# First layer of a two-layer transformer kernel as one fused program, expert rows in pages, and another order of score blocks in layer two

## The edit

The five programs of the first layer ahead of the routed experts become one, `layer_zero`. Attention units run in the same order, with 32 slots per batch for other work: in period p, attention is on batch p, the projections on batches p+1 and p+2, normalising, logits and choice of experts on batch p-1, and places, scatter and shared expert on batch p-2. All of this other work uses one PSUM bank (`misc`) in turn. Two periods without attention follow the last. Some work changes engines: the normalising and the modulation go from VectorE to ScalarE, the splitting of projections into bf16 parts to GpSimd. Attention output, normalised rows and their transposes stay in SBUF. Experts' rows get pages of 128 numbered batch by batch, with running counts. The experts' weights share SBUF with the buffers of attention and are loaded as these come free, most of them behind the last unit. In layer two the second set of score products is issued one by one between those of the first, in the order 1, 0, 3, 2, instead of in pairs.

```diff
-        projections(nc, mem, 0, x)
-        attention(nc, mem, 0)
-        after_attention(nc, mem, 0, x)
...
-        routing(nc, mem, 0)
-        spread_and_share(nc, mem, 0)
+        layer_zero(nc, mem)
         experts_any(nc, mem)
...
+def layer_zero(nc, mem):
...
+    TICKS = 32
+    LEAD = TICKS // 2
...
+        misc = c.enter_context(nc.psum_tensor("misc_l0", [P, 512], F32))
...
+        def projecting(p, t):
+            return (p + 2, t - LEAD) if t >= LEAD else (p + 1, t + LEAD)
...
+            # GpSimd, side_work(p, t): z = p - 2
+                if live(z) and 11 <= t < 11 + QB * K // 2:
...
+                    for n in (2 * (t - 11), 2 * (t - 11) + 1):
+                        g.indirect_dma_start(out=mem.xs_d[0:SLOTS[0] + 1, :],
...
+            # ScalarE, behind the units
+            evacuate(U - 1)
+            wait(stored, NST * B)
+            for n in range(BUSY):
+                load_second(n)
+            for n in range(E // 8):
+                load_first(n)
+            for p in (B, B + 1):
+                for t in range(TICKS):
+                    side_work(p, t)
...
+            # VectorE
+            for u in range(U):
+                if u % G == 0:
+                    work = side_work(u // G)
+                for s in range(QB):
+                    for j in range(4):
+                        if u + 2 < U:
+                            reduce_max((u + 2) * 16 + s * 4 + j)
+                        if s == 1 and u + 1 < U:
+                            split(u + 1, j)
+                        if s == 3 and j == 0 and u:
+                            finish(u - 1)
+                        for _ in range(2):
+                            next(work)
...
+            # TensorE
+            def take_bank(sem_, n):
+                if bank_free[0]:
+                    wait(*bank_free[0])
+                bank_free[0] = (sem_, n)
...
+                    if 3 <= t < 3 + HC:
+                        h = t - 3
+                        take_bank(g_r, HC * z + h + 1)
...
+                        wide(misc[:, :], lambda cc: up[:, cc, h * P:(h + 1) * P], lambda cc: hT_c[:, cc, :]).then_inc(g_ups, 1)
...
+            for u in range(U):
+                for s in range(QB):
...
+                    if ahead:
+                        max_scores(n)
+                    key_scores(g, 2)
+                    if ahead:
+                        max_scores(n + 1)
+                    key_scores(g, 3)
+                    side_work(u // G, t)
...
 def layer_one(nc, mem):
...
+        ORDER = (1, 0, 3, 2)
...
-                    key_scores(g, 1)
+                    key_scores(g, 2)
                     if ahead:
                         max_scores(n + 1)
+                    key_scores(g, 3)
                     side_work(u // G, u % G * QB + s)
                     if ahead:
                         max_scores(n + 2)
-                    if g + 1 < U * QB:
-                        key_scores(g + 1, 0)
+                    key_scores(g + 1, 0)
                     if ahead:
                         max_scores(n + 3)
+                    key_scores(g + 1, 1)
                     values(u, s)
```

More of the change, by code:

```diff
@@ L328, in projections @@
[L328 to L334, removed]
@@ new lines, in layer_zero @@
+        down = carve(HC * C).rearrange("p (h n) -> p h n", h=HC)
+        hid = carve(HC * S).rearrange("p (h n) -> p h n", h=HC)
+        negmax = sb("negmax", [P, 2, 4, QB])
+        mrest = sb("mrest", [16, P])
+        mparts = sb("mparts", [16, 2, 3, P], BF16)
+        rsum = sb("rsum", [P, QB, 4])
+        half = sb("half", [P, QB])
+        stats = sb("stats", [P, 2, QB, 6])
+        mv = sb("mv", [P, 2, QB, 2])
+        rstd = sb("rstd", [P, 2, QB])
+        nmr = sb("nmr", [P, 2, QB])
@@ new lines, in layer_zero @@
+        xn_c = sb("xn_c", [P, QB, C])
+        hT_c = sb("hT_c", [P, CC, S])
+        gates = sb("gates", [P, 3, C])
+        gate5 = sb("gate5", [P, C])
+        xb = sb("xb", [P, 2, QB, C])
+        hb = sb("hb", [P, 2, QB, C])
+        zrow = sb("zrow", [P, C])
+        ex = sb("ex", [P, QB, E])
+        sc = sb("sc", [P, QB, E])
+        bi = sb("bi", [P, QB, E + 4])
+        rep = sb("rep", [P, QB, E + 4])
+        hi = [sb(f"hi{n}", [P, QB * N, GS >> n]) for n in range(1, 4)]
+        lo = [sb(f"lo{n}", [P, QB * N, GS >> n]) for n in range(1, 4)]
@@ new lines, in layer_zero @@
+        mid = sb("mid", [P, QB * N, 2])
+        gsum = sb("gsum", [P, QB, N])
+        cmp = sb("cmp", [P, 2, QB, N, N])
+        lower = sb("lower", [P, N, N])
+        kept = sb("kept", [P, QB, N])
+        kth = sb("kth", [P, QB, 8])
+        selb = sb("selb", [P, QB, E], BF16)
+        cs = sb("cs", [P, 2, QB + 1, E], BF16)
+        ranks = sb("ranks", [P, QB * E + 2 * E])
+        pages_i = sb("pages_i", [P, 2 * E], I32)
+        pages = sb("pages", [P, 2, E])
+        new, sums = sb("new", [P, PAD + E]), [sb(f"sums{k}", [P, PAD + E]) for k in range(2)]
@@ new lines, in layer_zero @@
+        base = sb("base", [P, 1])
+        ends = sb("ends", [P, E])
+        begin = sb("begin", [P, E])
+        limit = sb("limit", [P, E])
+        old_off, new_off = sb("old_off", [P, E]), sb("new_off", [P, E])
+        last_end = sb("last_end", [P, E])
+        more = sb("more", [P, E])
+        shift = sb("shift", [P, QB, E])
+        slot = sb("slot", [P, QB, E])
+        idx = sb("idx", [P, QB, 8])
+        w = sb("w", [P, QB, E])
+        wsum = sb("wsum", [P, QB])
+        pick = sb("pick", [P, 2, K, E])
@@ L338, in _, with rows_of, cols @@
+        def projecting(p, t):
+            return (p + 2, t - LEAD) if t >= LEAD else (p + 1, t + LEAD)
+        def rows_of(tensor, b):
+            return tensor[b].rearrange("(i p) c -> p i c", p=P)
+        def cols(s):
+            return s * P, S
         @block.sync
         def _(sp):
[L340 to L362, removed]
@@ L393, in root @@
[L393 to L409, removed]
@@ L410, in _ @@
[L410 to L430, removed]
-                        root(b + 1)
-                else:
-                    if more:
-                        gather(b + 2, k, range(1))
-                    if not last:
-                        root(b + 1)
-                    if more:
-                        gather(b + 2, k, range(1, QB))
@@ L440, in _, with zero @@
-            batches(nc.gpsimd, body)
+            g = nc.gpsimd
+            TT = g.tensor_tensor
+            do = Chain(pool, pown)
+            g.memset(zrow[:, :], 0.0).then_inc(cleared, 1)
+            g.memset(half[:, :], -0.5).then_inc(cleared, 1)
+            for k in range(NBUF):
+                g.memset(ks[k][:, :], 1.0).then_inc(init, 1)
+            pool.wait_ge(cleared, 2)
+            def zero(n):
+                first, count = (0, FIRST) if n == 0 else (FIRST + (n - 1) * MORE, MORE)
+                rows = mem.xs_d[1 + first * P:1 + (first + count) * P, :].rearrange("(p r) c -> p r c", r=count)
+                g.dma_start(rows, zrow[:, :].unsqueeze(1).to_broadcast([P, count, C])).then_inc(zeroed, 16)
@@ new lines, in _, with mark, settled @@
+            TT, TS, STT = V.tensor_tensor, V.tensor_scalar, V.scalar_tensor_tensor
+            wait = v.wait_ge
+            marks = [0]
+            def mark(op):
+                marks[0] += 1
+                op.then_inc(own, 1)
+            def settled():
+                if marks[0]:
+                    wait(own, marks[0])
+            V.memset(vs[:, :, :, :], 0.0).then_inc(vset, 1)
+            wait(vset, 1)
+            for i in range(G):
+                V.memset(vs[:, :, i, D:D + 1], 1.0).then_inc(vset, 1)
@@ new lines, in _, with reduce_max @@
+            for cc in range(CC):
+                V.tensor_copy(wq[:, cc].rearrange("p (g d j) -> p g j d", j=4, d=D),
+                              mem.wq0[:, cc].rearrange("p (g j d) -> p g j d", j=4, d=D)).then_inc(wq_ok, 1)
+            def reduce_max(n):
+                u, s, j = n // 16, n // 4 % 4, n % 4
+                if n % 16 == 0 and u >= 2:
+                    wait(m_turned, u - 1)
+                wait(mx_done, n + 1)
+                V.tensor_reduce(negmax[:, u % 2, j, s:s + 1], side[:, n % 3, 0:(s + 1) * P], axis=AX.X, op=ALU.max, negate=True).then_inc(items, 1)
@@ new lines, in statistics, with choose @@
+            def statistics(which, src, done):
+                for i in range(QB):
+                    mark(V.bn_stats(stats[:, which, i, :], src[:, i, :]))
+                    yield
+                for i in range(QB):
+                    mark(V.bn_aggr(mv[:, which, i, :], stats[:, which, i, :]))
+                    yield
+                TS(mv[:, which, :, 1], mv[:, which, :, 1], EPS, None, ALU.add).then_inc(done, 1)
+                yield
+            def choose(b):
+                if b == 0:
+                    wait(cleared, 17)
+                wait(c_ex, b + 1)
+                mark(TS(ex[:, :, :], ex[:, :, :], 1.0, None, ALU.add))
+                yield
```

(142 more changed lines are left out.)

1669 lines of the change are left out of this document (594 added, 1075 removed).

## The computation

```python
h = _layernorm(x) * (1 + ca) + sa
x = x + ga * attn0(h)      # 16 query heads, 4 key heads, D=16, causal
h = _layernorm(x) * (1 + cb) + sb
x = x + gb * ffn0(h)       # 64 experts, 8 groups (4 kept), top 6; shared expert 256-512-256, relu squared
...                        # layer two: 32 query heads, 8 key heads, D=8, not causal, plus a memory read
...                        # layer two's experts: 32, 3 groups of 8 kept, top 4, at most 160 rows each

def _route(x2d, gate_w, gate_bias):
    scores = sigmoid(x2d @ gate_w.T); scores_b = scores + gate_bias
    grp_score = top_k(scores_b.reshape(T, 8, 8), 2)[0].sum(-1)   # keep the 4 best groups
    eidx = top_k(masked, 6)[1]
    w = scores[eidx] / (sum + 1e-20) * 2.5
routed = sum_e w[t, e] * relu2(h @ w1[e]) @ w2[e]
```

## The kernel as it stood

| what | value |
|---|---|
| median of 3 runs | 2949.03 us |
| profiled execution, own time | 2934.34 us |
| its span in the trace | 2932.9 us |
| mean granted TensorE clock | 0.833 |
| busy PE / DVE / ACT / POOL | 69% / 64% / 41% / 38% |
| DMA moved | 379.56 MB, 129 GB/s |
| HBM read / written | 193.42 / 199.28 MB |

### Its profile

One profiled execution on the slowest core, in us unless ns is written; L12 is line 12 of the kernel. 1 busy time (PEld: TensorE's weight loads), 2 busy tenths in 40 slices (PEclk: granted clock), 3 DMA queues, 4 the chain that ended last, 5 costly groups with the idle time before them and its releaser, 6 DMA issues. The chain is left out here.

```text
span 2932.9 us, 42820 instructions
## 1 busy us (share of the span) xinstructions
PE 2027.9 (69%) x12083; PEld 994.2 (34%) x12085; DVE 1880.8 (64%) x3855; ACT 1188.2 (41%) x2436; POOL 1122.9 (38%) x1194
## 2 busy tenths in 40 slices
PE   4758888732006749999255888888888888882590
PEld 2324444332003438888111222222222222221350
DVE  4747777578951215555244888888888897863464
ACT  0325545400001106666114675757575657660130
POOL 1111111141086750000453363747373825325480
PEclk7869999955557879999557999998989899996795
DMA  3734444468225537776236222322222312100587
GB/s 98 201 108 150 150 155 149 143 233 245 85 78 198 198 127 219 218 221 215 83 118 235 79 73 74 96 79 86 66 90 58 94 43 64 42 25 9 136 184 250
DMA packets 380203, 379.56 MB, mean 129 GB/s; under 512 B 96428, under 2 KB 346403, under 8 KB 380058
## 3 DMA queue, kind: packets, MB, share of 16 engines
q1 hardware_dynamic: 296746, 244.56, 27.5%
q0 software_dynamic: 45952, 111.76, 12.0%
q10 hardware_dynamic: 37360, 21.52, 2.7%
HBM read 193.42 MB, written 199.28 MB: 134 GB/s over the span
## 5 line engine op out<-in xcount | busy, mean ns | idle before, releaser
L2225 DVE TENSOR_REDUCE negmax_l<-side_l 128x1 f32<-128x512 f32 x1024 | 673.7, 682 | 198.5 <-PE side_l L2472 194.0
L2183 ACT ACTIVATE pt_l<-st_l 128x512 f32<-128x512 f32 x1024 | 547.0, 595 | 336.8 <-PE st_l L2483 330.5
L2472 PE MATMUL side_l<-ks_l,qs_l 48*128 48x512 bf16 x1024 | 365.3, 418 | 62.4 <-DVE negmax_l L2225 50.9
L2483 PE MATMUL st_l<-qs_l,ks_l 51*128 51x512 bf16 x1024 | 335.5, 411 | 63.3 <-DMA qs_l<-mparts_l 42.8
L2491 PE MATMUL pv_l<-pt_l,vb_l 128*32 128x512 f32 x2048 | 300.4, 661 | 11.9 <-ACT oT_l L2093 10.8
L840 DVE TENSOR_REDUCE negmax_b<-side_b 128x1 f32<-128x384 f32 (+3 forms) x512 | 229.0, 484 | 113.7 <-PE side_b L910 108.1
L826 ACT ACTIVATE pt_b<-st_b 128x1024 f32<-128x1024 f32 (+3 forms) x256 | 170.2, 703 | 223.4 <-PE st_b L922 221.5
L1974 POOL DMA_INDIRECT yk_l<-ys_d,gidx x192 | 190.2, 990 | 44.9 <-issue 40.5
L793 POOL DMA_DIRECT2D xs_d<-zero_b x128 | 69.1, 540 | 317.7 <-PE pv_b L929 310.4
L2472 PEld LDWEIGHTS side_l<-ks_l,qs_l 48*128 48x128 bf16 x1024 | 78.1, 96 | 325.0 <-DVE negmax_l L2225 201.7
L1691 DVE COPY xT_e<-ps_x_e 128x512 f32<-128x512 f32 x128 | 82.6, 687 | 161.4 <-PE ps_x_e L1648 161.4
(11 more groups left out here) (357 smaller groups left out, 4068.2 us busy)
## 6 DMA issues: line engine op xcount, KB each, us to landing
xs_d<-zero_b POOLq DMA_DIRECT2D x128, 256.0 KB, 3.5
xin_e<-xs_d SPq DMA_DIRECT2D x64, 512.0 KB, 4.2
ys_d<-y_e SPq DMA_DIRECT2D x64, 512.0 KB, 3.2
qs_b<-q_stack SPq DMA_DIRECT2D x32, 384.0 KB
qs_l<-q_stack SPq DMA_DIRECT2D x128, 96.0 KB
acc_d<-hb_l POOLq DMA_DIRECT2D x2, 4608.0 KB, 34.7
w_e<-in_L_ffn_w_experts ACTq DMA_DIRECT2D x16, 512.0 KB, 8.5
w_e<-in_L_ffn_w_experts ACTq DMA_DIRECT2D x8, 1024.0 KB, 9.5
```

Of the source, the lines that this page charges most:

```text
L2183: act(pt[:, s % 2, j, :], st[:, (g * 4 + j) % 3, :], ACT.Exp, scale=scale).then_inc(exp_done, 1)
L2225: V.tensor_reduce(negmax[:, u % 2, max_col(j), s:s + 1], side[:, n % 3, :], axis=AX.X, op=ALU.max, negate=True).then_inc(items, 1)
L2472: mm(side[:, n % 3, :], qs[k][r:r + RD, h, s * P:(s + 1) * P], ks[k][r:r + RD, :], start=True, stop=True).then_inc(mx_done, 1)
L2483: mm(st[:, n % 3, :], ks[k][r:r + KR, s * P:(s + 1) * P], qs[k][r:r + KR, h, :], start=True, stop=True).then_inc(st_done, 1)
```

## Measured

New time over old: 0.9732, so faster.

The changed kernel takes 2865.98 us (median of 4 runs, 2861.16 to 2869.77) against 2943.92 us of the kernel before beside it: ratio 0.9732, 95% interval 0.9699 to 0.9765. That is 78 us less; the forecast was 259 us less. The profiled execution of after has a span of 2864.1 us, 68.8 us less than before.

A forecast was written before the change was run, and what follows sets the result against it. The busiest engine of the fused loop, VectorE or TensorE, was taken to need about 645 us; with 125 us before and 75 us behind, experts start 245 us earlier, plus 15 us in layer two: 2690 us, between 2590 and 2810.

The forecast's parts named there:

- the stretch behind the loop: Layer one, after the fused loop: 75 us for the last two batches' routing, scatter and weight loads before the experts start.
- the loop: Layer one's fused attention loop: about 645 us, from VectorE's or TensorE's work at the fill of layer two's loop.
- the stretch ahead of it: Layer one, before the fused loop: 125 us for setup, one batch's projection and two units of maxima.
- That the middle stages would vanish under attention: Layer one, between attention and experts: laid under attention, they cost only the busiest engine's work; experts start 245 us earlier.
- The sums of busy time: Work in layer one's fused loop before allowing for fill: VectorE 509 us, TensorE 542 us.
- Layer two's order of score blocks: Layer two's loop: the new order of score blocks may fill TensorE better, given 15 us.
- The strongest way to lose: Fused loop: engines wait on the single PSUM bank, over 28 us per unit, loop 900 us, time near 2,970; slower 0.09.

## Looking back

### Why the prediction had the direction right and the size wrong

The kernel became 78 us faster where 259 us were forecast. The gain is the overlap of the first layer's stages: of the 68.8 us by which the two profiled executions differ, 66.1 us lie ahead of the first layer's experts. The forecast missed because three terms of its sum up to the experts' start were too small, by 179.7 us together: the stretch behind the loop by 97 us, the loop by 43.5 us and the stretch ahead of it by 39.2 us.

- **That the middle stages would vanish under attention.** Forecast: they cost only what the busiest engine of a fused loop has to do, and the experts start 245 us earlier. The overlap is there but is worth less. Before, seven batches' projections, attention and the stages behind it took about 91.7 + 360.9 + 516.0 = 968.6 us one after the other (the first figure is an estimate from the starts of the projections' stores); after, the loop and what follows it take 688.5 + 172.0 = 860.5 us. Of these 108 us, 42 are lost again ahead of attention: its first value product comes at 164.2 us, where the kernel before would have had it at 213.9 - 91.7 = 122.2 us without those seven projections.
- **The stretch behind the loop, 75 us forecast, measured 172.0 us: the step that failed most (97 us).** It was set as a lump for "routing, scatter and weight loads" and never followed through the programs in order. ScalarE starts 16 weight transfers of 512 KB behind its last unit and is held for 39.40 us; its copy of the ranks (the rows' places among those of their expert) stands behind them, and places, scatter and the last batch's norm behind that copy. With SyncE starting the same transfers the stretch took 143.8 us and the kernel 2840.69 us. So 28.2 of the 97 us are shown to be that. The rest is the chain of the last two batches, one after the other, with nothing to overlap: the first one's ranks, places and scatters (these from 910.66 us on), then the last one's norm, choice, ranks, places and 24 scatters (979.55 to 1014.4 us). The trace shows that chain; no run shortened it by itself, so its share of the miss stays open.
- **The stretch ahead of the loop, 125 us forecast, measured 164.2 us.** The first batch's stores stood beside a clearing transfer of 11264 KB; from 100 to 125 us no engine computed at all. With that transfer in eight pieces behind the start the first value product came at 128.7 us, so the 125 was about right for the chain alone; what it left out is a write that the change put there. The kernel before made the same zeros in 128 pieces, one after each block of attention. With the eight pieces the loop took 28.9 us longer, and the time was 2861.92 us. With each piece waiting for a block of the first batch's attention, and the weights started by SyncE, the first value product came at 127.5 us and the experts started 16.7 us earlier than with SyncE's weights alone; the kernel took 2828.78 us. So part of the clearing cost in both places where it was tried, both within the first batch's attention; spread over more of the loop it was not tried.
- **The loop, 645 us forecast, measured 688.5 us.** The sums of busy time came out (TensorE 542 us forecast, 539.75 measured; VectorE 509 and 493.77), in part by luck. TensorE's took attention at the clock of 1.00 that it had before; in the loop it was 0.90, and score products of 512 columns took 465 ns instead of 393. VectorE's left out the 79.23 us that it was busy before, from 50 to 200 us, with projections for the most part; most of that work went to other engines, and some 70 us of standing still came in (an estimate: what its instructions took beyond the shortest of their kind). What failed is the fill, the share of the time in which the busiest engines work, taken from the second layer's loop (0.83 and 0.79): here it is 0.79 and 0.72. No engine alone sets the loop: with the reductions over half of their columns VectorE had 74 us less work and the loop was 20 us shorter; with the shared expert's products halved TensorE had 24 us less and the loop was 18 us shorter; with five of GpSimd's elementwise operations on a quarter of their rows it was 27.8 us shorter. VectorE stands still while GpSimd runs such an operation (2540 ns for an instruction of 425 ns), a cost that the sum by engines couldn't hold. Three of the five had been VectorE's; the other two were GpSimd's before, but are now laid beside the choice of experts. What share of the 43.5 us each wait has stays open.
- **Layer two's order of score blocks, 15 us forecast, measured 3.1 us.** The new order took 39.6 us of TensorE's busy time from 1095 us of loop (931.65 to 892.08), but its waits for loads of the maxima (42.8 to 64.9 us) and for reductions (50.9 to 70.7 us) grew by about as much: TensorE's busy time wasn't what bounded that loop. The order alone was not tried; 3.1 us is read from two traces, and the kernels of the experiments, all with the new order, gave 1093.7 to 1101.6 us for the same stretch.
- **The strongest way to lose** (engines waiting for each other on the one shared PSUM bank until the loop takes 900 us) didn't come: at 21.5 us per unit the loop stayed far from the 28 that it asked for. The bank's cost by itself wasn't measured. The 2,970 us given for this case don't follow from the prediction's other terms either: 125 + 900 + 75 = 1100 us to the experts, against 1090.8 before, make about 2,958 us, or 2,943 with the 15 us of layer two.

### What to carry to other kernels

When stages are laid under a loop, follow the first and the last pass through every engine's program in order: here what filled and drained the loop took 164 and 172 us with little beside it, and 16 large transfers started by ScalarE held it for 39.4 us with the next step's input behind them. Don't take the fill of another loop for granted; add up which pairs of engines wait for each other in one slot, and look for instructions whose median is far above their minimum. A large clearing write needs a place where no store or small load that the next step needs stands beside it; before moving one, look at how the old schedule spread it.

### What the runs showed of the hardware

- VectorE operations on SBUF operands stood still while GpSimd ran an elementwise operation: 2540 ns instead of 425 ns beside operations of 2.4 us, and 920 ns where those were cut to a quarter (0.77 us). One on a single operand took 2.82 us instead of 0.29. The reductions, which read PSUM, were not touched: 483 ns on average after, 484 ns before. The Trainium skill, "SBUF — State Buffer", section "SBUF: two separate sides", says that the two engines share a pair of ports under an exclusive lock: of a GpSimd operation and a VectorE operation with two SBUF inputs or in a two-port mode, the one that starts first has the pair, and "the other fully blocks". The trace agrees that VectorE's operation stands until GpSimd's is over; which of the two started first it doesn't settle, as the record of one that stood begins 0.49 us before GpSimd's (950.51 and 951.00 us).
- Starting transfers held the engine that started them while the DMA engines were busy: 16 of 512 KB took 39.40 us of ScalarE (DMA share 0.88 to 1.06) and 46.46 us of SyncE, where the one transfer ahead of them took 0.37 and 0.43 us. Three loads of 4 KB took 18.16 us of SyncE behind stores and beside a clearing write, and 1.85 us for the unit before. What the engine is held by isn't shown.
- TensorE waited 29.6 us for those loads of 4 KB; 18.16 us of this are the time in which SyncE started them.
- Halving the shared expert's products went with a granted TensorE clock of 0.86 over the loop instead of 0.90, both between the levels 0.50 and 1.00 that shorter stretches show; of 55 us of work expected to go, 24 us went. That the lower clock is why was not tried by itself.
